# A graph kernel's attention sum: who adds the logit, and who widens the one-hots

## The chip, the cores and the metric

The kernel runs on one core of a Trainium2 chip. The metric is the device time of one execution in microseconds (us), the median of the runs. TensorE multiplies matrices, VectorE (DVE in the rows) and ScalarE (ACT) work elementwise, GpSimd (POOL) and SyncE (SP) mostly issue transfers here. Each engine takes its instructions from its own queue in order, and semaphores tie the queues together.

## The reference

Four graph layers follow each other on 3125 nodes with 256 features and 100000 edges sorted by destination; each adds its result to the node features and normalizes the rows. The change touches the second layer alone, an attention over edges:

```
h = x @ Wn.T + bn;  e = edge_attr @ We.T + be
a = leaky_relu(sum((h[src] + e) * attn), 0.01)      # one logit per edge
a = exp(a - segment_max(a, dst)[dst])
a = a / segment_sum(a, dst)[dst]
out = relu(segment_sum(h[src] * a, dst))
```

## The kernel before

Nodes lie in 25 blocks of 125. Edges are sorted into buckets by source block and destination block, cut into chunks of 128 edges and padded; eight chunks are a group. There are 146 groups (1168 chunks). For each chunk two one-hot matrices of 128 edges by 125 nodes, one for the sources and one for the destinations, have been written to device memory in bf16 by an earlier stage.

The attention sum is `phase_weighted` with tag `att`. Its steps, called blocks here, run over the 25 destination blocks d. Destinations are drawn unevenly: block 0 has 22 groups, block 1 has 10, block 2 has 9, blocks 3 to 6 have 7 each, blocks 7 and 8 have 6, block 9 has 5 and blocks 10 to 24 have 4 each. Within a block a loop runs over its groups g, and a group is worked in four parts f of two chunks:

- SyncE brings the group's bf16 one-hots into a ring of four slots (`Ring.on_sp`).
- VectorE (`attend`) turns the destination one-hots of the next group into `far` (0 where the destination fits, minus 1e30 elsewhere; L1672), and for each of the eight chunks writes `power` = min(negated max + logit, far) (L1683). `negated` is the negated segment maximum of block d, laid along the free dimension; the logit is one number per edge, so per partition.
- ScalarE (`widen`) copies the source one-hots of a part from bf16 to fp32 into `left` (L1626), waits for the part's `power`, and writes its exponential to `right` (L1630).
- TensorE (L1608) multiplies `left` and `right` of each chunk into a PSUM tile chosen by the chunk's source block. The offsets of the eight tiles are loaded from SBUF into registers by TensorE's own queue at the head of each group (L173).

`left`, `right` and `power` have one buffer per part: the next group's part waits until TensorE has read `left` and `right` (semaphores `used`) and until ScalarE has read `power` (`right_ready`). TensorE reports each part.

At the end of a block ScalarE and VectorE copy the 25 PSUM tiles to SBUF (L1645, L1705), and VectorE normalizes the rows of block d - 2 (L1765 to L1776), for which ScalarE takes one square root (L1758). TensorE multiplies the copied tiles of block d - 1 with the node features (L1579) after the groups of block d. ScalarE's function table has to hold the exponential for L1630 and the square root for L1758, so a table load (ACT_TABLE_LOAD) stands before the first exponential of block 0 and of blocks 3 to 24, and before the square roots. The compiler places these loads.

Two later stages, tags `gin` and `gou`, use the same function without attention: there VectorE multiplies the destination one-hots by an edge weight (L1694) and ScalarE only copies (L1626).

Of the kernel before, what the change touches and what calls it, by code (L numbers as in the profile page):

```python
# [7 lines left out]
ALU = mybir.AluOpType  # L8
ACT = mybir.ActivationFunctionType
AX = mybir.AxisListType  # L10
ds = bass.ds
# [5 lines left out]
P = 125  # L17
NB = N // P
EC = E // P
L = 128  # L20
BUCKETS = NB * NB
G = 8
RING = 4
PARTS = 4
W = G // PARTS
# [1478 lines left out]
def phase_weighted(nc, k, tag, by_dst, H, width, weight, make, attention=None, scratch=None):  # L1504
# [13 lines left out]
    with ctx:  # L1518
        s = Scope(nc, ctx, tag)
        ring = Ring(s, (SRC, DST))  # L1520
        lf, rf = (SRC, DST) if by_dst else (DST, SRC)
        left, right = s.sb("left", [L, PARTS, W, P]), s.sb("right", [L, PARTS, W, P])
# [4 lines left out]
        left_ready, right_ready, used = (s.steps(n, PARTS, PARTS, head=1) for n in ("left", "right", "used"))  # L1527
# [9 lines left out]
        if attention:  # L1537
            logit, negated = attention
            far, power = s.sb("far", [L, 2, G * P], bf16), s.sb("power", [L, PARTS, W, P])
            measured, powered = s.sem("measured"), s.steps("powered", PARTS, PARTS, head=1)  # L1540
        rights_read = measured if attention else right_ready.sem(PARTS - 1)

        def blocks(eng, step):
# [19 lines left out]
        with nc.Block() as block:  # L1563
# [55 lines left out]
            @block.scalar  # L1619
            def _(act):  # L1620
                def widen(g):
                    r = act.snap(g % RING, min_val=0, max_val=RING - 1)
                    act.wait_ge(ring.arrived, g + 1)
                    for f in range(PARTS):
                        used.freed(act, g, f)
                        nc.scalar.copy(left[:, f, :, :].rearrange("p c n -> p (c n)"), ring.slot(r, lf, W * f, W * f + W)  # L1626
                                       ).then_inc(left_ready.sem(f), 1)
                        if attention:
                            powered.after(act, g, f)
                            nc.scalar.activation(right[:, f, :, :], power[:, f, :, :], ACT.Exp).then_inc(right_ready.sem(f), 1)  # L1630

                def take(d):
                    act.wait_ge(summed, d + 1)
                    nc.scalar.copy(hooks["rows"](act, d), product(0)).then_inc(read, 1)  # L1634

                def step(d, h, n):
                    g0, g1 = group_range(act, k, d)
                    widen(g0)
                    if n == 2 and by_dst:
                        take(d - 2)  # L1640
                    with act.Fori(g0 + 1, g1) as g:
                        widen(g)
                    tiles_full(act, g1)
                    tiles_free(act, d, n)
                    nc.scalar.copy(T[h][:, 0:half, :], tiles_of(ps)[:, 0:half, 0:P]).then_inc(moved, 1)  # L1645
                    if n == 2 and by_dst:
                        hooks["act"](act, d - 2)

                left_ready.begin(act)
                if attention:  # L1650
                    right_ready.begin(act)
                blocks(act, step)
                act.drain().then_inc(left_ready.sem(PARTS - 1), RING)
                if by_dst:
                    for d in (NB - 2, NB - 1):
                        take(d)
                        hooks["act"](act, d)

            @block.vector
            def _(dve):  # L1660
# [12 lines left out]
                                    ALU.add, ALU.mult).then_inc(measured, 1)  # L1673

                def attend(d, g):
                    powered.freed(dve, g, PARTS - 1)
                    measure(g + 1)
                    dve.wait_ge(measured, g + 2)
                    for f in range(PARTS):
                        right_ready.freed(dve, g, f)  # L1680
                        for c in range(W):
                            q = W * f + c
                            ins = v.scalar_tensor_tensor(power[:, f, c, :], negated[:, ds(d, 1), :].rearrange("p a n -> p (a n)"),  # L1683
                                                         logit[:, ds(G * g + q, 1)],
                                                         far[:, ds(g % 2, 1), q * P:(q + 1) * P].rearrange("p a n -> p (a n)"),
                                                         ALU.add, ALU.min)
                        ins.then_inc(powered.sem(f), 1)

                def weigh(g):
                    r = dve.snap(g % RING, min_val=0, max_val=RING - 1)  # L1690
# [27 lines left out]
                hooks["start"](dve)  # L1718
                if attention:
                    powered.begin(dve)  # L1720
                    dve.sem_inc(measured, 1)
                    measure(0)
                else:
                    right_ready.begin(dve)
                blocks(dve, step)
                dve.drain().then_inc(rights_read, RING)
                if by_dst:
                    for d in (NB - 2, NB - 1):
                        hooks["dve"](dve, d)
                else:  # L1730
                    for f in range(2):
                        added.freed(dve, NB - 1, f)
                    add(NB - 1)
                    hooks["done"](dve)
# [477 lines left out]
```

## Time and profile before

| | us |
|---|---|
| median of 3 runs | 5911.24 (5909.8 to 5918.94) |
| profiled execution | 5912.06 |
| its span, first to last instruction | 5910.3 |
| attention sum, first far to last copy of tiles | 3170.0 to 3825.6 of the span |

The profile is that of the profiled execution. Busy shares are of the whole span, over stages with different limits; the attention sum is about a ninth of it. Start times in the rows count from the span's start, and the engine that a queue instruction belongs to has a q behind its name.

### The profile page before, as it was taken

How to read it: one execution, taken by the hardware profiler on the slowest of the kernel's cores; microseconds unless marked ns; L12 is line 12 of the kernel's file. 1: busy time of each engine (PE TensorE's matmuls, PEld its weight loads, DVE VectorE, ACT ScalarE, POOL GpSimd, SP SyncE). 2: the span in 40 equal slices, each digit the busy share in tenths (PEclk: the TensorE clock that was granted, in tenths of full speed). 3: DMA queues.
4: the chain of work that ended last, by engine and by line, in shares of the span. 5: the costliest groups of instructions: out<-in, count | busy, mean ns of one | idle time of the engine just before them, and what ended most of it. 6: DMA issues, size and time to landing. Idle time of an engine off the chain costs nothing. (4 is left out here: it accounts for less than half of the span.)

```text
span 5910.3 us, 111547 instructions
## 1 busy us (share of the span) xinstructions
PE 4043.8 (68%) x22847; PEld 3174.3 (54%) x22848; DVE 3126.7 (53%) x9525; ACT 1693.7 (29%) x5024; POOL 1152.8 (20%) x875
## 2 busy tenths in 40 slices
PE   6555476555599997740004889967899777887977
PEld 4333233222488876630004778847788666665466
DVE  8999865544311221137777776644433455564432
ACT  2444300011100003320004776614433333322211
POOL 2888877777000000000000000000000000000000
PEclk9999955555799995555557999989999999998999
DMA  3333355555444433332223433224333432224054
GB/s 120 103 103 103 80 154 152 153 146 157 142 136 128 136 106 96 96 92 73 71 66 114 129 108 98 92 67 148 125 108 107 137 106 89 83 73 107 5 164 132
DMA packets 344885, 651.02 MB, mean 110 GB/s; under 512 B 78356, under 2 KB 257714, under 8 KB 341687
## 3 DMA queue, kind: packets, MB, share of 16 engines
q1 hardware_dynamic: 313498, 600.57, 33.3%
q0 software_dynamic: 28064, 10.54, 2.2%
q10 hardware_dynamic: 3250, 39.06, 1.8%
q8 instruction: 30, 0.49, 0.0%
q14 instruction: 43, 0.35, 0.0%
HBM read 511.26 MB, written 137.84 MB: 110 GB/s over the span
## 5 line engine op out<-in xcount | busy, mean ns | idle before, releaser
L895 POOL DMA_INDIRECT slots<-all_B,put_index x800 | 1116.3, 1395 | 341.6 <-issue 239.5
L695 DVE TENSOR_SCALAR put_ring<-all_iota_bf,all_edges 128x125 bf16<-128x125 bf16 x2432 | 442.9, 327 | 353.8 <-PE put_ps L871 222.1
L871 PE MATMUL put_ps<-put_ring 128*125 x1168 | 330.6, 361 | 243.5 <-issue 231.5
L1457 PE MATMUL c_po<-all_A,c_T 125*125 125x256 f32 (+1 forms) x2500 | 452.8, 336 | 13.9 <-DMA c_T<-counts 13.9
L871 PEld LDWEIGHTS put_ps<-put_ring 128*125 x1168 | 210.3, 180 | 460.5 <-issue 393.6
L1457 PEld LDWEIGHTS c_po<-all_A,c_T 125*125 125x125 f32 x2500 | 394.6, 196 | 60.0 <-issue 16.7
L1608 PE MATMUL gou_ps<-gou_right,gou_left 128*125 128x125 f32 x2336 | 328.5, 302 | 118.2 <-issue 79.4
L1794 POOL DMA_DIRECT2D cat<-gin_y x25 | 13.3, 534 | 2003.7 <-ACT gin_y L1634 2003.7
L1694 DVE TENSOR_TENSOR gin_right<-gin_ring,all_edges 128x250 f32 x584 | 223.9, 418 | 306.7 <-PE gin_ps L1608 241.2
L1608 PEld LDWEIGHTS gou_ps<-gou_right,gou_left 128*125 128x125 f32 x2336 | 305.8, 211 | 138.4 <-issue 138.2
L1098 PE MATMUL max_ps<-all_ident,max_tops 128*125 128x128 f32 x25 | 5.1, 393 | 537.3 <-DVE max_tops L1064 537.3
L1608 PE MATMUL att_ps<-att_right,att_left 128*125 128x125 f32 x2336 | 301.9, 282 | 98.0 <-ACT att_right L1630 62.9
L1608 PE MATMUL gin_ps<-gin_right,gin_left 128*125 128x125 f32 x2336 | 292.9, 280 | 87.9 <-issue 84.9
L1626 ACT CAST gou_left<-gou_ring 128x250 f32 x584 | 219.5, 400 | 454.8 <-PE gou_ps L1608 421.8
L1608 PEld LDWEIGHTS att_ps<-att_right,att_left 128*125 128x125 f32 x2336 | 273.4, 190 | 122.6 <-issue 118.0
L1608 PEld LDWEIGHTS gin_ps<-gin_right,gin_left 128*125 128x125 f32 x2336 | 269.1, 190 | 107.6 <-issue 107.5
L1694 DVE TENSOR_TENSOR gou_right<-gou_ring,all_edges 128x250 f32 x584 | 227.7, 418 | 183.6 <-PE gou_ps L1608 83.0
L1683 DVE SCALAR_TENSOR_TENSOR att_power<-soft_negated,soft_logit,att_far 128x125 f32 (+1 forms) x1168 | 316.4, 344 | 4.6 <-ACT att_right L1630 4.5
L1059 DVE SCALAR_TENSOR_TENSOR max_top<-max_far,soft_logit,max_top x1168 | 318.1, 346 | 0.0
L1589 PE MATMUL gou_ps<-all_A,gou_T 125*125 (+1 forms) x1250 | 305.5, 393 | 12.2 <-DVE all_B L1667 12.2
L1098 PEld LDWEIGHTS max_ps<-all_ident,max_tops 128*125 128x125 f32 x25 | 4.9, 304 | 537.4 <-DVE max_tops L1064 537.4
L725 ACT ACTIVATE put_ps<-put_ps 125x125 f32<-125x125 f32 x800 | 204.8, 256 | 308.6 <-DVE put_hit L589 308.5
(322 smaller groups left out, 7128.8 us busy)
## 6 DMA issues: line engine op xcount, KB each, us to landing
c_T<-counts SPq DMA_DIRECT2D x375, 312.5 KB, 2.9
hot<-put_ring SPq DMA_DIRECT2D x152, 500.0 KB
att_ring<-hot SPq DMA_DIRECT2D x302, 250.0 KB, 2.7
gin_ring<-hot SPq DMA_DIRECT2D x302, 250.0 KB, 2.7
gou_ring<-hot SPq DMA_DIRECT2D x302, 250.0 KB, 2.7
all_A<-in_edge_attr_dram SPq DMA_DIRECT2D x100, 448.0 KB
counts<-all_X ACTq DMA_DIRECT2D x25, 1525.9 KB
lhs_ring<-hot SPq DMA_DIRECT2D x151, 250.0 KB, 2.6
```

What stands on the lines that cost most here:

```text
L695: ins = v.tensor_scalar(ring[:, j, field, c * P:(c + 1) * P], k["iota_bf"][:, :], word(k, G * g + c, field), None, ALU.is_equal)
L725: ins = nc.scalar.activation(pL[t][:, c, 0:P], pL[t][:, c, 0:P], ACT.Sign, accum_out=order[:, u, C // 2 * t + c:C // 2 * t + c + 1])
L871: ins = t_.matmul(ps[0:P, ds(tiles[c], P)], left, right, start=False, stop=False, skip_group_check=True)
L895: nc.gpsimd.indirect_dma_start(slots, bass.IndirectOffsetOnAxis(index[:, C * g + j:C * g + j + 1], 0), stage[:, C * g + j, :], None).then_ ...
L1059: ins = v.scalar_tensor_tensor(top(d)[:, c * P:(c + 1) * P], far[:, ds(g % 2, 1), c * P:(c + 1) * P].rearrange("p a n -> p (a n)"), logit[ ...
L1457: ins = nc.tensor.matmul(po[0:P, h, 0:width], T[0:P, PIECES * h + q, t * P:(t + 1) * P], H[:, PB * q + t, 0:width], start=(q == 0 and t == 0),
L1589: ins = t_.matmul(product(r, 2 * D)[:, q % 2 * D:q % 2 * D + D], T[h][:, q, :], row(H, d)[:, 0:width], start=True, stop=True)
L1608: ins = t_.matmul(ps[0:P, ds(four[(W * f + c) % 4], P)], left[:, f, c, :], right[:, f, c, :], start=False, stop=False, skip_group_check=True)
L1626: nc.scalar.copy(left[:, f, :, :].rearrange("p c n -> p (c n)"), ring.slot(r, lf, W * f, W * f + W)).then_inc(left_ready.sem(f), 1)
L1683: ins = v.scalar_tensor_tensor(power[:, f, c, :], negated[:, ds(d, 1), :].rearrange("p a n -> p (a n)"), logit[:, ds(G * g + q, 1)], far[: ...
L1694: v.tensor_tensor(right[:, f, :, :], ring.slot(r, rf, W * f, W * f + W).rearrange("p (c n) -> p c n", n=P), weight(G * g + W * f, W).unsqu ...
L1794: pool.dma_start(k["cat"][ds(d, 1), :, 0:D].rearrange("o p n -> (o p) n"), y[:, :]).then_inc(stored, 16)
```

## The change

VectorE no longer adds the logit. It takes min(far, negated max) for four chunks in one instruction, two instructions per group, and `powered` has two semaphores in place of four. ScalarE adds the logit as the bias of the exponential; a bias is one number per partition, so each chunk has an instruction of its own, eight per group. The fp32 copies of the source one-hots go from ScalarE to VectorE, behind the two `power` instructions of the same group. `widen` stays for the other two stages.

```
--- before.py
+++ after.py
@@ -1537,7 +1537,7 @@
         if attention:
             logit, negated = attention
             far, power = s.sb("far", [L, 2, G * P], bf16), s.sb("power", [L, PARTS, W, P])
-            measured, powered = s.sem("measured"), s.steps("powered", PARTS, PARTS, head=1)
+            measured, powered = s.sem("measured"), s.steps("powered", 2, 2, head=1)
         rights_read = measured if attention else right_ready.sem(PARTS - 1)
 
         def blocks(eng, step):
@@ -1625,9 +1625,16 @@
                         used.freed(act, g, f)
                         nc.scalar.copy(left[:, f, :, :].rearrange("p c n -> p (c n)"), ring.slot(r, lf, W * f, W * f + W)
                                        ).then_inc(left_ready.sem(f), 1)
-                        if attention:
-                            powered.after(act, g, f)
-                            nc.scalar.activation(right[:, f, :, :], power[:, f, :, :], ACT.Exp).then_inc(right_ready.sem(f), 1)
+
+                def exponents(g):
+                    for f in range(PARTS):
+                        used.freed(act, g, f)
+                        if f % 2 == 0:
+                            powered.after(act, g, f // 2)
+                        for c in range(W):
+                            ins = nc.scalar.activation(right[:, f, c, :], power[:, f, c, :], ACT.Exp,
+                                                       bias=logit[:, ds(G * g + W * f + c, 1)])
+                        ins.then_inc(right_ready.sem(f), 1)
 
                 def take(d):
                     act.wait_ge(summed, d + 1)
@@ -1635,22 +1642,22 @@
 
                 def step(d, h, n):
                     g0, g1 = group_range(act, k, d)
-                    widen(g0)
+                    turn = exponents if attention else widen
+                    turn(g0)
                     if n == 2 and by_dst:
                         take(d - 2)
                     with act.Fori(g0 + 1, g1) as g:
-                        widen(g)
+                        turn(g)
                     tiles_full(act, g1)
                     tiles_free(act, d, n)
                     nc.scalar.copy(T[h][:, 0:half, :], tiles_of(ps)[:, 0:half, 0:P]).then_inc(moved, 1)
                     if n == 2 and by_dst:
                         hooks["act"](act, d - 2)
 
-                left_ready.begin(act)
-                if attention:
-                    right_ready.begin(act)
+                (right_ready if attention else left_ready).begin(act)
                 blocks(act, step)
-                act.drain().then_inc(left_ready.sem(PARTS - 1), RING)
+                if not attention:
+                    act.drain().then_inc(left_ready.sem(PARTS - 1), RING)
                 if by_dst:
                     for d in (NB - 2, NB - 1):
                         take(d)
@@ -1673,18 +1680,22 @@
                                     ALU.add, ALU.mult).then_inc(measured, 1)
 
                 def attend(d, g):
-                    powered.freed(dve, g, PARTS - 1)
+                    r = dve.snap(g % RING, min_val=0, max_val=RING - 1)
+                    powered.freed(dve, g, 1)
                     measure(g + 1)
                     dve.wait_ge(measured, g + 2)
+                    for h in range(2):
+                        for f in (2 * h, 2 * h + 1):
+                            right_ready.freed(dve, g, f)
+                        half = 4 * P
+                        v.tensor_tensor(power[:, 2 * h:2 * h + 2, :, :].rearrange("p f c n -> p (f c) n"),
+                                        far[:, ds(g % 2, 1), half * h:half * h + half].rearrange("p a (c n) -> p (a c) n", n=P),
+                                        negated[:, ds(d, 1), :].to_broadcast([L, 4, P]), ALU.min
+                                        ).then_inc(powered.sem(h), 1)
                     for f in range(PARTS):
-                        right_ready.freed(dve, g, f)
-                        for c in range(W):
-                            q = W * f + c
-                            ins = v.scalar_tensor_tensor(power[:, f, c, :], negated[:, ds(d, 1), :].rearrange("p a n -> p (a n)"),
-                                                         logit[:, ds(G * g + q, 1)],
-                                                         far[:, ds(g % 2, 1), q * P:(q + 1) * P].rearrange("p a n -> p (a n)"),
-                                                         ALU.add, ALU.min)
-                        ins.then_inc(powered.sem(f), 1)
+                        used.freed(dve, g, f)
+                        v.tensor_copy(left[:, f, :, :].rearrange("p c n -> p (c n)"), ring.slot(r, lf, W * f, W * f + W)
+                                      ).then_inc(left_ready.sem(f), 1)
 
                 def weigh(g):
                     r = dve.snap(g % RING, min_val=0, max_val=RING - 1)
@@ -1718,12 +1729,15 @@
                 hooks["start"](dve)
                 if attention:
                     powered.begin(dve)
+                    left_ready.begin(dve)
                     dve.sem_inc(measured, 1)
                     measure(0)
                 else:
                     right_ready.begin(dve)
                 blocks(dve, step)
                 dve.drain().then_inc(rights_read, RING)
+                if attention:
+                    dve.drain().then_inc(left_ready.sem(PARTS - 1), RING)
                 if by_dst:
                     for d in (NB - 2, NB - 1):
                         hooks["dve"](dve, d)
```

What this does to ScalarE's queue, first at the head of a block that has a table load in front of its exponentials (in the unrolled loop body). Semaphores are shown by the names that their numbers had first: cnt_counted, cnt_hot, cnt_fields_out and cnt_blocks_out are `used` of parts 0 to 3; cnt_filled is `powered` of part 0 before, and of the first half of the group after. ISA and REGISTER_ALU are register work of the queue. Before:

```order
L1623 REGISTER_ALU
L1626 ISA [waits cnt_counted,att_arrived]
L1626 COPY att_left<-att_ring 128x250
L80 REGISTER_ALU
L1630 ACT_TABLE_LOAD
L1630 ACTIVATE att_right<-att_power 128x250 [waits cnt_filled]
L1626 ISA [waits cnt_hot]
L1626 COPY att_left<-att_ring 128x250
```

And after, at the same place:

```order
L80 REGISTER_ALU [waits cnt_counted]
L1635 ISA [waits cnt_filled]
L1635 ACT_TABLE_LOAD
L1635 ACTIVATE att_right<-att_power,soft_logit 128x125
L1635 ISA
L1635 ACTIVATE att_right<-att_power,soft_logit 128x125
L1635 ISA [waits cnt_hot]
L1635 ACTIVATE att_right<-att_power,soft_logit 128x125
```

The copies are gone, and the wait for `powered`, which the exponential itself carried behind the table load, is now carried by the register instruction that works out the bias's address, in front of the table load.

VectorE's loop over the groups before, from the loop's head (cnt_raw_in is `powered` of part 3; cnt_prefixed, cnt_grouped, cnt_summed and cnt_m5ed are `right_ready` of parts 0 to 3; cnt_stored is `measured`):

```order
L1671 REGISTER_ALU [waits cnt_raw_in]
L1672 ISA [waits att_arrived]
L1672 ISA
L1672 TENSOR_SCALAR att_far<-att_ring 128x1000
L1683 ISA [waits cnt_prefixed,cnt_stored]
L1683 REGISTER_ALU
L1683 SCALAR_TENSOR_TENSOR att_power<-soft_negated,soft_logit,att_far 128x125
L1683 ISA
L1683 SCALAR_TENSOR_TENSOR att_power<-soft_negated,soft_logit,att_far 128x125
```

And after:

```order
L1678 REGISTER_ALU [waits cnt_consts]
L1679 ISA [waits att_arrived]
L1679 ISA
L1679 TENSOR_SCALAR att_far<-att_ring 128x1000
L1691 ISA [waits cnt_grouped,cnt_prefixed,cnt_stored]
L1691 TENSOR_TENSOR att_power<-att_far,soft_negated 128x500
L1691 ISA [waits cnt_m5ed,cnt_summed]
L1691 TENSOR_TENSOR att_power<-att_far,soft_negated 128x500
L1697 ISA [waits cnt_counted]
L1697 COPY att_left<-att_ring 128x250
L1697 ISA [waits cnt_hot]
L1697 COPY att_left<-att_ring 128x250
```

Eight instructions have become two with twice the waits each, and the copies stand behind both, each with a wait for TensorE's `used` that this loop did not have before. TensorE's queue is the same in both programs but for line numbers.

## Rows read from the trace of the kernel before

**Rows 1.** Page, busy time by engine, whole span

```profile
PE 4043.8 (68%) x22847; PEld 3174.3 (54%) x22848; DVE 3126.7 (53%) x9525; ACT 1693.7 (29%) x5024; POOL 1152.8 (20%) x875
```

**Rows 2.** Timeline, TensorE, attention's block 0: start, length, engine, line, work [idle before]

```profile
3204.71 2.03 PE L1608 MATMUL att_ps<-att_right,att_left 128*125 128x125 f32 x16 [0.93 <-ACT att_right L1630]
3207.72 2.00 PE L1608 MATMUL att_ps<-att_right,att_left 128*125 128x125 f32 x16 [0.99 <-ACT att_right L1630]
```

**Rows 3.** Timeline, TensorE, stage gin, its first block

```profile
4009.73 2.00 PE L1608 MATMUL gin_ps<-gin_right,gin_left 128*125 128x125 f32 x16 [0.89 <-issue]
4012.58 2.00 PE L1608 MATMUL gin_ps<-gin_right,gin_left 128*125 128x125 f32 x16 [0.85 <-issue]
```

**Rows 4.** By line, stage gin: count | busy us, mean ns | idle

```profile
L1694 DVE TENSOR_TENSOR gin_right<-gin_ring,all_edges 128x250 f32 x552 | 211.3, 418 | 293.0 <-PE gin_ps L1608 233.2 <-SPq L215 46.7 <-issue 10.9
```

**Rows 5.** TensorE's queue in the attention, L173: ns min/median/max

```profile
L173 PEldq TENSOR_LOAD <-all_tile_at x146: 587/592/608, 3169.0 to 3820.5; - x146
```

**Rows 6.** Timeline, all engines, block 19 from its table load on

```profile
3703.34 1.28 ACT L1630 ACT_TABLE_LOAD   x1
...
3704.52 0.42 DVE L1672 TENSOR_SCALAR att_far<-att_ring  x1 [2.59 <-issue]
3704.94 2.17 DVE L1683 SCALAR_TENSOR_TENSOR att_power<-soft_negated,soft_logit,att_far 128x125 f32 x8
3705.58 0.41 ACT L1630 ACTIVATE att_right<-att_power 128x250 f32<-128x250 f32 x1 [0.96 <-DVE att_power L1683]
...
3707.40 0.41 ACT L1630 ACTIVATE att_right<-att_power 128x250 f32<-128x250 f32 x1
3707.56 0.42 DVE L1672 TENSOR_SCALAR att_far<-att_ring  x1 [0.46 <-DVE att_power L1683]
...
3707.62 1.99 PE L1608 MATMUL att_ps<-att_right,att_left 128*125 128x125 f32 x16
...
3709.82 2.15 PE L1608 MATMUL att_ps<-att_right,att_left 128*125 128x125 f32 x16 [0.21 <-issue]
...
3710.63 0.41 ACT L1630 ACTIVATE att_right<-att_power 128x250 f32<-128x250 f32 x1
...
3712.93 2.01 PE L1608 MATMUL att_ps<-att_right,att_left 128*125 128x125 f32 x16 [0.96 <-ACT att_right L1630]
...
3715.80 2.00 PE L1608 MATMUL att_ps<-att_right,att_left 128*125 128x125 f32 x16 [0.86 <-ACT att_right L1630]
```

**Rows 7.** Timeline, block 20, three of its rows

```profile
3725.23 0.42 DVE L1672 TENSOR_SCALAR att_far<-att_ring  x1 [2.21 <-issue]
...
3728.10 0.41 ACT L1630 ACTIVATE att_right<-att_power 128x250 f32<-128x250 f32 x1
...
3734.12 2.00 PE L1608 MATMUL att_ps<-att_right,att_left 128*125 128x125 f32 x16 [0.96 <-issue]
```

**Rows 8.** By line, kernel's wide VectorE instructions, whole span

```profile
L1667 DVE TENSOR_TENSOR all_B<-all_B,gou_ps 125x512 f32<-125x512 f32 x300 | 203.8, 686 | 74.7 <-PE gou_ps L1589 74.6
```

**Rows 9.** Source L360: a cast in SBUF on VectorE, 800 elements, ns min/median/max

```profile
L360 DVE CAST cnt_sbf<-all_A x1: 577/577/577, 20.2 to 20.2; 125x800 bf16<-125x800 f32 x1
```

**Rows 10.** By line, in the attention's window: ScalarE and its table loads

```profile
L1630 ACT ACTIVATE att_right<-att_power 128x250 f32<-128x250 f32 x584 | 238.4, 408 | 52.4 <-DVE att_power L1683 51.9
L1630 ACT ACT_TABLE_LOAD x23 | 29.5, 1283 | 0.4
```

**Rows 11.** By line, whole span: ScalarE with a bias per partition, then two without

```profile
L1383 ACT ACTIVATE c_dt<-c_pd,c_b 128x125 f32<-128x125 f32 x25 | 9.2, 367 | 35.5 <-PE c_pd L1366 35.5
L1378 ACT COPY c_ht<-c_pt 128x125 f32<-128x125 f32 x25 | 6.6, 265 | 80.5 <-PE c_pt L1359 80.5
L1302 ACT COPY c_xt<-c_pt 128x250 f32<-128x250 f32 x50 | 18.4, 368 | 319.9 <-PE c_pt L1286 319.9
```

**Rows 12.** Timeline, ScalarE, an instruction with a bias per partition and the next one

```profile
400.70 0.29 ACT L732 ACTIVATE all_B<-put_dot,ord_becol 125x8 f32 x1
400.89 0.33 ACT L718 CAST put_theirs<-put_ps 25x225 bf16<-25x225 f32 x1
```

## The prediction

> **What bounds the kernel now.** The page's busy times come first: no engine is busy throughout, TensorE at 68% and VectorE at 53% of the span [rows 1], so the stage has to be read by itself. The attention sum runs from 3170 to 3826 us, and the timeline of TensorE inside it shows two regimes.
>
> In block 0 groups begin 3.01 us apart, and each wait ends with ScalarE's exponential [rows 2]. That is VectorE's pace: its loop takes 3.04 us, from one `far` at 3704.52 to the next at 3707.56 [rows 6]. ScalarE waits for `power` there.
>
> In the short blocks the pace is another. The last two groups of block 19 begin 2.87 us apart, 2.00 us of matmuls and 0.86 idle [rows 6]. Stage `gin` is the control: the same TensorE loop, a VectorE that does four 0.42 us instructions per group [rows 4], and still 2.85 us per group with 0.85 to 0.89 idle put down to "issue" [rows 3]. TensorE's queue loads eight tile offsets at the head of each group, 0.59 us each time [rows 5], and does register work and a branch around it, with few matmuls queued ahead. So about 2.87 us is what TensorE's own queue needs for a group, and faster VectorE or ScalarE can't lower it. The most that the steady pace can give is 0.14 us per group, in blocks 0 and 1 alone.
>
> What is left is the head of each block. While TensorE spends 11 us on the product of the block before, the other two prepare the first group. In block 19 TensorE starts it at 3707.62, and the last part's exponential, begun at 3707.40, ends at 3707.81 [rows 6]: nothing to spare. The next group's last part ends at 3711.04 and TensorE's following group begins at 3712.93, 1.89 us later [rows 6]. That delay is TensorE's queue again: it must pass the last part's wait before it can load the next offsets. Hence a late last part of the first group is paid in full.
>
> **The change part by part.**
>
> *ScalarE per group.* Before, four copies and four exponentials: from 3705.58 to 3707.40 are three parts, 0.607 each, 2.43 us per group [rows 6]. After, eight exponentials of half the size. A PSUM copy of 250 elements takes 0.368 us, of 125 0.265: 0.10 less; a bias per partition costs 0.10 more, 0.367 against 0.265 [rows 11]. So each takes about 0.41 - 0.10 + 0.10 = 0.41 us [rows 10, 11]. The one instruction with such a bias that has a close follower lasts 0.29 and is followed after 0.19 [rows 12], an overlap of 0.10; I take a pitch of 0.305, 2.44 us per group. The other end is no overlap, 0.40, 3.2 us per group. Below 0.27 nothing speaks for.
>
> *VectorE per group.* `far` stays at 0.42. A two-operand instruction takes 0.418 for 250 elements [rows 4] and 0.686 for 512 with PSUM [rows 8], so 0.67 for 500. Eight `power` instructions take 2.17 in all [rows 6]; two now take about 0.67 + 0.59, since followers overlap by 0.08. A copy of 250 to fp32 is not in the trace. Its ends are 0.42, the 250-element product's, and 0.16, the part of that which doesn't grow with length (0.418 less 250 times 1.02 ns, the slope between 0.418 and 0.686). Nearest is a cast of 800 in 0.577 [rows 9], hence (0.577 - 0.16) / 800 = 0.52 ns per element: 0.29 us, pitch 0.21. Sum: 0.42 + 1.18 + 0.84 = 2.44, and 0.2 for the loop's register work, about 2.65; with the 0.46 idle that now stands before `far` [rows 6] 2.9, with copies at 0.42 3.15. I take 2.65, below TensorE's 2.87.
>
> *New waits.* The copies wait for `used`, and behind them stand the next group's `far` and `power`. At TensorE's pace part 3 of a group is freed 2.1 us after its start; copy, `far`, half a `power` bring the next-but-one group's first exponentials to about 4.5, needed at 5.6. Covered by 1 us; if VectorE needs over 2.87 the cover is gone.
>
> *The table load.* This is the step that counts. Before, the load ran at 3703.34, under VectorE's work, and the exponential alone waited [rows 6]. Now the wait for `powered` sits on the register instruction in front of the load, so 1.28 us [rows 10] start only when the first half of `power` is done. For block 19: `far` 3704.52, + 0.42, + 0.67, + 0.1 for the wait and register work, + 1.28, + 7 x 0.305, + 0.40 = 3709.53 for the last exponential, where 3707.81 stood. With 1.89 the second group begins at 3711.42, not 3709.82: 1.60 late. Its own last part, held back by ScalarE before (3.11 to the third group), no longer is, so the third begins 2.87 later at 3714.29 against 3712.93: 1.36 late, and the rest keeps that. The other kind of block (the two alternate, the loop being unrolled by two) goes likewise: 3725.23 + 5.01 = 3730.24 for the last exponential, before 3728.10 + 0.41; third group at 3730.24 + 1.89 + 2.87 = 3735.00 against 3734.12 [rows 7]: 0.88 late. Mean 1.12, times 22 blocks (3 to 24): + 24.6 us.
>
> The trace of before bounds what a load costs beyond its 1.28: an exponential began 2.24 us after a load's start [rows 6], so at most 0.96 more. I take 0, the end nearest to the row of the load itself; the other end is 23 x 0.96 = 22 us. The Trainium skill, "ScalarE: Activation LUTs", section "What ACT_TABLE_LOAD costs", puts a switch at 1283 ns and a drain of about 1380, some 2.66 us. The 1283 agrees with the row; 2.66 doesn't fit the 2.24. By that page the sum would be 23 x 1.38 = 32 us higher.
>
> *Blocks 0 and 1.* The last exponential of the first group comes 0.42 + 0.67 + 0.1 + 2.14 + 0.40 = 3.73 after `far`, before 3.29 (3707.81 - 3704.52): + 0.44 each, and block 0 has a load, + 1.28: + 2.2. Their pace falls from 3.01 to 2.87 on 28 of 32 groups: - 3.9. Block 2 has no load and its start is under the product of the block before: 0.
>
> Sum: 24.6 + 2.2 - 3.9 = + 22.9. The profiled execution took 5912.06, the median is 0.8 lower: 5935.
>
> **The rivals.**
> - The load has a tail that the old order hid. For: no row has an exponential straight behind a load. Against: 2.24. It gives up to 5935 + 22 = 5957. (The drain of the Trainium skill's page above is this mechanism; its own figure would give 5967.)
> - VectorE becomes the bound, its copies running at the product's rate: 3.15 a group, 0.28 more on the 96 groups that are not the first two of a block: + 27, 5962. Against: rows 9. For: the two types are swapped there.
> - ScalarE's biased exponentials don't overlap: last part 0.7 later in 24 blocks, + 16, and 3.2 per group, 0.33 on 96, + 32: 5983. Against: rows 12.
> - The load runs ahead after all and the change does no more than trade work. Then the last part is 0.44 late: 0.32 less 0.24 in a block like 19, about 0.4 early in the other, so 11 x (0.08 - 0.4) = - 3.5, with blocks 0 and 1 at - 3: 5906. Against: the order of the queue.
> - Not slower: the 0.86 idle of TensorE is no queue limit but a wait that sooner data would end, and groups fall to VectorE's 2.65. That is 0.22 to 0.26 on 96 groups, - 21 to - 25, which cancels the load: 5910 to 5914. It decides from a pace under 2.75. Against: `gin` at 2.85 with both engines light.
>
> **How the numbers follow.** Chances: forecast 0.64 (own range 5924 to 5947), load's tail 0.12, VectorE 0.09, no overlap 0.04, load ahead 0.08, TensorE not the limit 0.03. About 0.2%, 12 us, is what a measurement can tell from no change. Below 5899 lies a tail of the last two, 0.03; within 12 us the rest of them and the low edge of the forecast, 0.12; above 5923, 0.85. The range 5918 to 5965 leaves out those two and the highest, some 0.17.
>
> **What would show it.** Right: in blocks 3 to 24 the Exp table load begins after the first 500-element `power` has ended, the first group's matmuls are stretched by waits for ScalarE, and later groups stay 2.85 to 2.89 apart, in block 0 too. Copies of about 0.29 us and exponentials 0.31 apart. Wrong: a load that still ends before `power`; groups closer than 2.8; or VectorE busy without a gap in block 0 with groups over 3 us apart.

## The result and the profile after

The change makes the kernel slower: 5941.03 us, the median of 7 runs (lowest 5930.01), against 5911.47 for the kernel before (7 runs), a ratio of 1.0044, interval 1.0032 to 1.0056. The forecast was 5935. The profiled execution took 5944.66 (span 5943.0) against 5912.06. One of the seven runs took 7108.03 at a mean granted clock of 0.615, where the other six had 0.823 to 0.827; the ratio leaves it out.

A stage is measured below from the first to the last instruction that touches one of its tiles. By that the attention sum took 680.9 us before (3168.7 to 3849.7) and 702.4 after (3181.2 to 3883.6): 21.5 more, where the working had 22.9. The other 8 us of the difference of medians lie outside the code that was changed; they are taken up with the last experiments.

The page's busy line after, where [rows 1] had the one of before: VectorE has 292 instructions and 11 us less, ScalarE 19 us less, and yet the span is longer. Busy time didn't decide.

```profile
PE 4052.6 (68%) x22847; PEld 3179.4 (53%) x22848; DVE 3115.6 (52%) x9233; ACT 1674.7 (28%) x5024; POOL 1152.5 (19%) x875
```

The view by line, attention's window after (line, engine, work, count | busy us, mean ns | idle before and who ended it):

```profile
L1635 ACT ACTIVATE att_right<-att_power,soft_logit 128x125 f32<-128x125 f32 x1168 | 354.7, 387 | 54.9 <-DVE att_power L1691 53.6 <-PE att_ps L1608 0.6
...
L1691 DVE TENSOR_TENSOR att_power<-att_far,soft_negated 128x500 f32 x210 | 135.4, 677 | 40.7 <-ACT att_right L1635 36.2 <-DVE att_far L1679 0.4
L1697 DVE CAST att_left<-att_ring 128x250 f32 x584 | 129.4, 283 | 6.9 <-PE att_ps L1608 6.5
...
L1635 ACT ACT_TABLE_LOAD x23 | 29.5, 1283 | 156.9 <-DVE att_power L1691 156.9
```

The last row is the change in one line. In [rows 10] the table load had 0.4 us of idle time in front of it: ScalarE went straight into it. Now ScalarE stands 156.9 us in front of its 23 loads, waiting for `power`.

Block 19 after, in three timelines that answer to [rows 6]: ScalarE first, then VectorE, then TensorE (start, length, engine, line, work, how many in a run [idle before and releaser]).

```profile
3733.35 1.28 ACT L1635 ACT_TABLE_LOAD   x1 [4.43 <-DVE att_power L1691]
3734.64 2.43 ACT L1635 ACTIVATE att_right<-att_power,soft_logit 128x125 f32<-128x125 f32 x8
...
3737.24 2.42 ACT L1635 ACTIVATE att_right<-att_power,soft_logit 128x125 f32<-128x125 f32 x8
```

```profile
3732.15 0.42 DVE L1679 TENSOR_SCALAR att_far<-att_ring  x1 [2.59 <-issue]
3732.56 1.27 DVE L1691 TENSOR_TENSOR att_power<-att_far,soft_negated 128x500 f32 x2
3733.75 0.88 DVE L1697 CAST att_left<-att_ring 128x250 f32 x4
...
3737.88 0.88 DVE L1697 CAST att_left<-att_ring 128x250 f32 x4
```

```profile
3735.58 2.43 PE L1608 MATMUL att_ps<-att_right,att_left 128*125 128x125 f32 x16
3739.00 2.00 PE L1608 MATMUL att_ps<-att_right,att_left 128*125 128x125 f32 x16 [0.99 <-DVE att_left L1697]
3741.83 2.00 PE L1608 MATMUL att_ps<-att_right,att_left 128*125 128x125 f32 x16 [0.83 <-issue]
3744.69 2.00 PE L1608 MATMUL att_ps<-att_right,att_left 128*125 128x125 f32 x16 [0.85 <-ACT att_right L1635]
```

Read them against `far`. Before, the load began 1.18 ahead of `far`; now it begins 1.20 behind it, when the first `power` is done. The last exponential of the first group ends 4.92 behind `far` (3734.64 + 2.43), where it ended 3.29 behind it. TensorE's first group, which took 1.99, is drawn out to 2.43, and its second begins 3.42 after the first, where it was 2.2. From there on the groups are 2.83 and 2.86 apart. From one copy of the tiles to the next the block is 1.25 longer than before, and block 20, the other kind, is 0.81 longer.

TensorE in block 0 after, where [rows 2] showed 3.01 from group to group:

```profile
3218.63 2.00 PE L1608 MATMUL att_ps<-att_right,att_left 128*125 128x125 f32 x16 [0.83 <-issue]
3221.49 2.00 PE L1608 MATMUL att_ps<-att_right,att_left 128*125 128x125 f32 x16 [0.86 <-ACT att_right L1635]
3224.33 2.00 PE L1608 MATMUL att_ps<-att_right,att_left 128*125 128x125 f32 x16 [0.83 <-issue]
```

They are 2.84 to 2.86 apart: the pace is the one that `gin` had in [rows 3].

### The profile page after: what moved, and what is told of

Its sections match the earlier page's. It is cut to its first block and busy times, and to the rows that moved or that the text cites. A ratio compares the mean times of both kernels' runs of the same rounds, so it can differ in the third digit from the quotient of the medians.

```text
span 5943.0 us, 111648 instructions
## 1 busy us (share of the span) xinstructions
PE 4052.6 (68%) x22847; PEld 3179.4 (53%) x22848; DVE 3115.6 (52%) x9233; ACT 1674.7 (28%) x5024; POOL 1152.5 (19%) x875
## 5 line engine op out<-in xcount | busy, mean ns | idle before, releaser
L695 DVE TENSOR_SCALAR put_ring<-all_iota_bf,all_edges 128x125 bf16<-128x125 bf16 x2432 | 443.9, 321 | 364.1 <-PE put_ps L871 292.8
L1635 ACT ACTIVATE att_right<-att_power,soft_logit 128x125 f32<-128x125 f32 x1168 | 354.7, 387 | 54.9 <-DVE att_power L1691 53.6
```

The lines of the kernel that those rows point to most:

```text
L695: ins = v.tensor_scalar(ring[:, j, field, c * P:(c + 1) * P], k["iota_bf"][:, :], word(k, G * g + c, field), None, ALU.is_equal)
L1635: ins = nc.scalar.activation(right[:, f, c, :], power[:, f, c, :], ACT.Exp, bias=logit[:, ds(G * g + W * f + c, 1)])
```

## The experiments

The theory: the load, pushed behind the wait for `power`, is what costs, and TensorE's queue holds the pace at 2.87, so the faster loops of the other engines buy nearly nothing. The rivals: the new loops themselves cost (VectorE's copies wait for TensorE, and `far` and `power` stand behind them), or the pace is not the queue's.

**The load ahead of the wait.** In the changed kernel a first exponential of one column, which waits for nothing, is put in front of each block's first group; the load then belongs to it.

```
                     turn = exponents if attention else widen
+                    if attention:
+                        nc.scalar.activation(first[:, :], logit[:, 0:1], ACT.Exp)
                     turn(g0)
```

> The changed kernel with one more instruction: at the head of each block ScalarE takes the exponential of one logit per partition into a spare column, so that the table load stands ahead of the wait for power. If the load behind the wait is the cause: the last exponential of a block's first group ends about 3.6 us after far, not 4.9 to 5.05; the second group begins 2.2 to 2.5 us after the first, not 3.4; the attention stage (first instruction to last of its tiles) falls from 702.4 to about 676 us, a little under the 680.9 of the kernel before. If the copies on VectorE or the biased exponentials are the cause, the stage stays at 697 or more.

5917.92 (10 runs), ratio 1.0009 (0.9999 to 1.0018); the stage took 687.4, where 676 was expected. So moving the load ahead gives back 15.0 of the 21.5, and 6.5 remain that the theory doesn't have. Block 20 of this kernel shows them; ScalarE, VectorE, TensorE:

```profile
3728.21 1.28 ACT L1648 ACT_TABLE_LOAD   x1 [0.97 <-issue]
...
3731.34 2.43 ACT L1636 ACTIVATE att_right<-att_power,soft_logit 128x125 f32<-128x125 f32 x8 [1.63 <-DVE att_power L1694]
...
3734.46 2.43 ACT L1636 ACTIVATE att_right<-att_power,soft_logit 128x125 f32<-128x125 f32 x8 [0.44 <-PE att_ps L1609]
3737.93 2.43 ACT L1636 ACTIVATE att_right<-att_power,soft_logit 128x125 f32<-128x125 f32 x8 [1.05 <-DVE att_power L1694]
```

```profile
3729.98 0.42 DVE L1682 TENSOR_SCALAR att_far<-att_ring  x1 [2.09 <-issue]
...
3734.57 1.43 DVE L1700 CAST att_left<-att_ring 128x250 f32 x4
3736.60 0.42 DVE L1682 TENSOR_SCALAR att_far<-att_ring  x1 [0.60 <-issue]
3737.12 1.27 DVE L1694 TENSOR_TENSOR att_power<-att_far,soft_negated 128x500 f32 x2
```

```profile
3733.57 4.24 PE L1609 MATMUL att_ps<-att_right,att_left 128*125 128x125 f32 x32
3738.86 2.43 PE L1609 MATMUL att_ps<-att_right,att_left 128*125 128x125 f32 x16 [1.04 <-ACT att_right L1636]
3742.28 2.01 PE L1609 MATMUL att_ps<-att_right,att_left 128*125 128x125 f32 x16 [0.98 <-DVE att_left L1700]
```

The load now runs under VectorE's work, and the first exponential comes 1.36 after `far` (2.49 in block 19 of the changed kernel). But the four copies for the second group take 1.43, not 0.88: three of them wait until TensorE, in its first group since 3733.57, has read the part. The loop's next round, `far` and then the `power` of the third group, stands behind them and begins at 3736.60; ScalarE waits 1.05 for that `power`; TensorE's third group is drawn out to 2.43, and the fourth is late. In block 19 of the changed kernel the same copies find their buffers already read (3737.88, 0.88 for all four), because there the load has made the group late. The two costs lie over each other.

**The old kernel with the load behind the wait.** One line, in the kernel before: ScalarE waits for the first `power` at the head of a block's first group, ahead of its copy and of the load.

```
-                def widen(g):
+                def widen(g, late=False):
+                    if late:
+                        powered.after(act, g, 0)
...
-                    widen(g0)
+                    widen(g0, late=bool(attention))
```

> The kernel before with one wait moved: in the first group of each block ScalarE waits for power of part 0 at the head, so that the first copy and the table load stand behind it. Nothing else of the change is in it. If the load behind the wait is the cause: the last exponential of the first group ends about 4.8 us after far, not 3.28, blocks 3 to 24 grow by 1.0 to 1.3 us each and the attention stage from 680.9 to about 706. If the cause is the copies on VectorE or the bias, the stage stays within 8 us of 680.9 (only the first copy is late, 0.3 us per block).

5939.39 (5 runs), ratio 1.0042 (1.0028 to 1.0056), the stage 710.8 (706 expected): 29.9 more than before, by the position of the load and of one copy alone. Blocks 1 and 2, which have the moved wait and copy but no load, are as long as before (33.27 for 33.29, 35.50 for 35.55); blocks 3 to 24 are 1.1 to 1.6 longer each. In those the copy stands in front of the load and takes 0.42 of the delay (3728.29 to 3728.71 in block 20), so some 9 of the 29.9 may be the copy's; the run doesn't part the two. Block 20, ScalarE and TensorE:

```profile
3728.71 1.28 ACT L1632 ACT_TABLE_LOAD   x1
3730.00 0.41 ACT L1632 ACTIVATE att_right<-att_power 128x250 f32<-128x250 f32 x1
...
3731.81 0.41 ACT L1632 ACTIVATE att_right<-att_power 128x250 f32<-128x250 f32 x1
```

```profile
3730.65 2.50 PE L1608 MATMUL att_ps<-att_right,att_left 128*125 128x125 f32 x16 [0.46 <-ACT att_right L1632]
3734.14 2.00 PE L1608 MATMUL att_ps<-att_right,att_left 128*125 128x125 f32 x16 [0.99 <-issue]
```

The picture of the changed kernel's blocks, without any of its other edits. The last exponential ends at 3732.22, and the second group begins 1.92 later, as in [rows 6] (1.89) and in the changed kernel (1.93). The delay is the same here, where no copy of VectorE's is in play, so the `att_left` that the row of the changed kernel names as the releaser didn't cause it. An exponential begins 1.29 after the load's start, in both kernels: no tail.

**TensorE without its offsets, load ahead.**

```
-                        at.load(g)
+                        if not attention:
+                            at.load(g)
```

> The kernel of the run with the load ahead, in which the attention leaves out the loads of the tile offsets: all groups use the first group's eight tiles, and the tiles are zeroed over their whole width. If TensorE's queue sets the 2.85 us per group, groups come at VectorE's pace, about 2.65, or 2.3 if VectorE is faster than I think; the stage falls under 660. If the pace is set by VectorE, ScalarE or the waits between them, groups stay 2.8 to 2.9 apart.

The attention leaves out the loads: every group uses the first group's eight tiles. 5931.24 (one run), the stage 700.0, where under 660 was expected. TensorE in block 0:

```profile
3214.29 2.43 PE L1615 MATMUL att_ps<-att_right,att_left 128*125 128x125 f32 x16 [0.63 <-ACT att_right L1644]
3217.02 2.09 PE L1615 MATMUL att_ps<-att_right,att_left 128*125 128x125 f32 x16 [0.29 <-DVE att_left L1708]
```

With the offsets gone the groups are 2.72 apart, and what TensorE waits for are the other engines, which now wait for each other: in two groups ScalarE stands 0.64 in front of a `power`, and VectorE 0.39 for a `right`. So the queue's work was what held 2.86, and the loop of the other two is next, 0.14 behind it. The queue's own instructions (waits, register work, branch, load) say the same: in block 0 of the changed kernel they follow each other through a whole group, 3221.40 to 3224.23, with no gap over 0.12. The stage as a whole tells nothing about the pace: this kernel also makes the seven short zeroing matmuls of a block seven of 512 columns, which delay its first group.

**The offsets loaded sooner.** The changed kernel, with the next group's offsets loaded in the middle of a group, in all stages that use this loop.

```
+                    at.load(g0)
                     with pe.Fori(g0, g1) as g:
-                        at.load(g)
                         for f in range(PARTS):
...
+                            if W * f == 4:
+                                at.load(g + 1)
```

> The changed kernel with the tile offsets of the next group loaded by TensorE's queue before the waits of part 2, not at the head of the next group. If the queue has to pass the last part's wait before it loads, and works without a pause otherwise: the second group of a block begins about 0.6 us sooner, the attention stage falls by 13 us to about 689, and later groups stay 2.83 to 2.9 apart, since the queue does as much work per group as before. If the 0.86 us idle of a group is the wait for the load alone, groups come at 2.65 or less and the stage falls by over 30 us; gin and gou gain too.

It got slower, where the stage was expected at 689: 6015.92 (4 runs), ratio 1.0175 (1.0158 to 1.0192), the stage 738.3. TensorE in block 0:

```profile
3212.58 2.48 PE L1610 MATMUL att_ps<-att_right,att_left 128*125 128x125 f32 x16 [0.54 <-issue]
3215.66 2.40 PE L1610 MATMUL att_ps<-att_right,att_left 128*125 128x125 f32 x16 [0.61 <-issue]
```

The idle time between groups fell from 0.86 to about 0.58, but the matmuls were drawn out from 2.00 to 2.4 and more: 3.08 between these two, a median of 3.04 in block 0. The load was not hidden by its new place. `gin` and the following stage, whose other engines are light, lost 27.6 and 17.9. Why it got slower by 0.18 a group is only in part known: the queue's instructions in a round of the loop add up to 1.65, not 1.59, and in the group that begins at 3212.58 the queue also stands some 0.2 in front of a wait in its middle. So this run doesn't show that the sum of the queue's work alone sets the pace.

**The changed kernel again**, unchanged, beside three more:

> The changed kernel once more. Its attention stage was 702.4 us, 21.5 over before, while the whole was 30 over; the slot stage ahead of it (tag put), which the change does not touch, took 1458.0 instead of 1445.7. If that belongs to the program, put takes 1456 to 1460 again; if it varies from execution to execution, put takes something between 1445 and 1458, and the attention 702 again.

5940.58 (4 runs) against 5914.87 (15 runs of before), ratio 1.0040 (1.0025 to 1.0056). The attention took 703.2, as in the first execution. The stage that took 12.3 more in the first, `put` (1445.7 before, 1458.0 after), took 1447.6 here with the same code. 25.7 between the medians, 22.3 in the attention: the 3.4 left over is small beside the 17 us by which the runs of before differ among themselves (5906.22 to 5923.27). In `put` VectorE's L695 waits for TensorE 222.1 us before, 292.8 after and 249.2 in this execution. What sets that in an execution stays open; the same code gave both times, so it isn't the change.

**The copies on GpSimd, load ahead.** Nothing of VectorE's loop then waits for TensorE's `used`.

```
-                    for f in range(PARTS):                 # VectorE, attend
-                        used.freed(dve, g, f)
-                        v.tensor_copy(left[...], ring.slot(...)).then_inc(left_ready.sem(f), 1)
...
+                        pool.wait_ge(ring.arrived, g + 1)  # GpSimd, a loop over all groups
+                        for f in range(PARTS):
+                            used.freed(pool, g, f)
+                            nc.gpsimd.tensor_copy(left[...], ring.slot(...)).then_inc(left_ready.sem(f), 1)
```

> The kernel of the run with the load ahead, with the fp32 copies of the source one-hots on GpSimd, which is idle in this stage. That run's stage stayed 6.5 us above the kernel before, with far of the third group held behind copies that wait for used. If this new wait in VectorE's queue is what is left, far no longer stands behind used, groups after the second come 2.85 to 2.9 apart and the stage falls from 687.4 to about 675, under the 680.9 of before. If what is left is the later first power or the biased exponentials, it stays at 684 or more. A copy on GpSimd may take up to 0.7 us before it sets the pace; slower ones would put the stage over 690.

5908.88 (11 runs), ratio 0.9991 (0.9982 to 1.0000); the stage took 676.6, 10.8 less than with the copies on VectorE and 4.3 less than before. Block 20, ScalarE and TensorE:

```profile
3737.19 4.92 ACT L1636 ACTIVATE att_right<-att_power,soft_logit 128x125 f32<-128x125 f32 x16 [0.49 <-PE att_ps L1609]
```

```profile
3736.30 4.24 PE L1609 MATMUL att_ps<-att_right,att_left 128*125 128x125 f32 x32
3741.50 2.00 PE L1609 MATMUL att_ps<-att_right,att_left 128*125 128x125 f32 x16 [0.95 <-issue]
3744.36 2.01 PE L1609 MATMUL att_ps<-att_right,att_left 128*125 128x125 f32 x16 [0.86 <-issue]
```

ScalarE goes through two groups without a gap where it waited 1.05, the third group's matmuls are not drawn out, and the fourth begins 8.06 after the first, not 8.71. The copies' place in VectorE's queue was the rest of the cost. The run takes their waits and their 0.88 away together and doesn't part the two.

**The two halves of the change.** The bias alone, with the load ahead and the copies left on ScalarE (the loop of `exponents` gets the copy back); and the copies alone, moved in the kernel before to the end of VectorE's `attend`.

> The run with the load ahead, but the copies stay on ScalarE: the logit as bias and the wide power alone. ScalarE then has eight exponentials at 0.29 and four copies at 0.29 to 0.3 per group, 3.5 us: groups 3.5 apart, the stage about 60 us longer than with the copies on VectorE, 745 to 755. If the biased exponentials were free beside the copies, groups would stay at 2.87 and the stage under 690.

> The kernel before with the copies of the source one-hots moved to VectorE behind the eight power instructions, nothing else; the table load stays ahead of the wait. VectorE has 0.42 + 8 x 0.26 + 4 x 0.2 and 0.2 to 0.4 of register work, 3.5 to 3.7 us: groups 3.6 apart, the stage 745 to 765. If VectorE's copies fitted beside power, groups would stay at 3.0 and the stage under 690.

Bias alone: 6008.26 (one run), stage 776.0, over the expectation. In block 0 a part of ScalarE's work takes 0.88, four of them 3.5:

```profile
3221.14 0.68 ACT L1640 ACTIVATE att_right<-att_power,soft_logit 128x125 f32<-128x125 f32 x2
...
3222.03 0.69 ACT L1640 ACTIVATE att_right<-att_power,soft_logit 128x125 f32<-128x125 f32 x2
```

Copies alone: 5953.59 (one run), stage 723.0, under the expectation of 745 to 765. VectorE in block 0:

```profile
3219.93 0.41 DVE L1672 TENSOR_SCALAR att_far<-att_ring  x1
...
3222.34 0.87 DVE L1691 CAST att_left<-att_ring 128x250 f32 x4
3223.13 0.40 DVE L1672 TENSOR_SCALAR att_far<-att_ring  x1
```

The loop takes 3.20, not 3.6: the 0.46 idle that stood before `far` [rows 6] is gone, the copies fill it. In one run each, neither half is worth anything alone. The bias overloads ScalarE unless the copies leave it, and the copies overload VectorE unless the eight `power` instructions become two.

**By halves.** If TensorE's queue sets the pace, fewer waits in it should lower it. The GpSimd kernel, with its copies in two instructions of 500 elements and TensorE waiting for `left` twice a group instead of four times; and the same for `right` too.

```
+            left_ready = s.steps("lefts", 2, 2, head=1)
...
-                            left_ready.after(pe, g, f)
+                            if f % 2 == 0:
+                                left_ready.after(pe, g, f // 2)
```

> The kernel of the run with the copies on GpSimd, whose copies now take two parts at a time: TensorE's queue waits for left twice per group, not four times. Between two matmul parts the queue spends 0.1 us on such a wait, so if its work sets the 2.86 us, groups come 2.65 apart and the stage falls from 676.6 to about 655, the whole to about 5888. If not the number of waits but data sets the pace, groups stay at 2.85 or, with copies of 500 elements on GpSimd too coarse, get longer.

> The same, with right reported by halves too: four waits per group fewer than in the run with copies on GpSimd. By the queue's work groups would come at 2.45; ScalarE's eight exponentials take 2.35 and now wait for halves, so I expect 2.5 to 2.6, the stage about 645 and the whole about 5878. If the coarser hand-over costs more than the waits give, it is slower than the run with left alone by halves.

`left` by halves: 5895.33 (6 runs), ratio 0.9969 (0.9957 to 0.9981) against 5914.38 of before (18 runs; this run and the next were on another chip than the experiments above), stage 663.4, where 655 was expected. It beats both kernels. Block 20, TensorE:

```profile
3725.71 1.99 PE L1613 MATMUL att_ps<-att_right,att_left 128*125 128x125 f32 x16
3728.11 2.00 PE L1613 MATMUL att_ps<-att_right,att_left 128*125 128x125 f32 x16 [0.41 <-POOL att_left L1759]
3730.80 2.00 PE L1613 MATMUL att_ps<-att_right,att_left 128*125 128x125 f32 x16 [0.68 <-POOL att_left L1759]
3733.47 2.00 PE L1613 MATMUL att_ps<-att_right,att_left 128*125 128x125 f32 x16 [0.67 <-POOL att_left L1759]
```

2.67 to 2.69 apart, and 2.62 to 2.71 in block 0: some 0.2 less for two waits less. Behind such a wait the queue's next instruction begins 0.106 after it, so two are 0.21. In blocks like 19, though, the groups are 2.80 and 2.81 apart; there the queue stands some 0.17 in front of a wait, put down to GpSimd's copy, which now takes 500 elements at a time. That GpSimd's wider copies have no other part in the gain was not tried by itself. With `right` by halves too it was 5906.63 (12 runs), 0.9988 (0.9979 to 0.9996), stage 676.1 where 645 was expected: a miss. The second group of its block 20 is drawn out and the third begins 3.09 after it:

```profile
3725.98 2.34 PE L1615 MATMUL att_ps<-att_right,att_left 128*125 128x125 f32 x16 [0.40 <-POOL att_left L1761]
3729.07 2.00 PE L1615 MATMUL att_ps<-att_right,att_left 128*125 128x125 f32 x16 [0.75 <-ACT att_right L1642]
```

TensorE now waits for four exponentials where it waited for two, and at a block's head, where ScalarE is just ahead, the matmuls pay for that. In the later groups of block 0 the pace is 2.73 to 2.75, not below that of `left` alone, and the wait that ends last is the one for ScalarE: the queue no longer sets it. That this is all of the 12.7 between the two kernels was not tried by itself.

## Why the prediction was right, point by point

- *The table load.* Right, and the step that counted. The last exponential was put at 5.01 behind `far` in both kinds of block and ended 4.92 and 5.05 behind it; the second group was to begin 1.89 later and began 1.93 later; the blocks of four groups were to be 1.36 and 0.88 longer and are 1.25 and 0.81 longer. Load ahead and load behind, in the new code and (with one copy) in the old, show it is the load.
- *The load's tail.* Nothing, as taken: the first exponential begins 1.29 after the load's start. The Trainium skill, "ScalarE: Activation LUTs", section "What ACT_TABLE_LOAD costs", has a drain of about 1380 ns beside the load's 1283; the 1283 is in the rows here, the drain is in none of them.
- *ScalarE.* Eight exponentials take 2.43 from the first start to the last end, where the working had 7 x 0.305 + 0.40 = 2.53; one takes 0.387, not 0.41, at a pitch of (2.43 - 0.38) / 7 = 0.29.
- *VectorE.* Two `power` 1.27 and four copies 0.88, of 0.283 each (0.29 predicted); an unblocked loop, `far` to `far`, takes 2.4 to 2.5 (3732.15 to 3734.54 after, 3729.98 to 3732.50 with the load ahead), not 2.65. It stays below TensorE's pace; in the run without offsets it and ScalarE, each waiting for the other, come to 2.72, only 0.14 below.
- *TensorE's pace.* 2.84 to 2.86 in block 0, as `gin` had it. That it is the queue's work is shown by taking some away: 2.72 without the load, some 2.66 with two waits less.
- *New waits, "covered by 1 us".* This holds where the load makes the second group late: in block 19 of the changed kernel the third group's first exponential begins 4.58 after TensorE's first group (3740.16 - 3735.58; 4.5 predicted) and the group 6.25 after it. It fails elsewhere, in the changed kernel too, in blocks 0 and 1. Block 0, VectorE, ScalarE, TensorE:

```profile
3192.35 0.29 DVE L1697 CAST att_left<-att_ring 128x250 f32 x1 [0.55 <-PE att_ps L1608]
3193.15 0.42 DVE L1679 TENSOR_SCALAR att_far<-att_ring  x1 [0.51 <-issue]
...
3194.30 2.43 ACT L1635 ACTIVATE att_right<-att_power,soft_logit 128x125 f32<-128x125 f32 x8 [1.26 <-DVE att_power L1691]
...
3195.22 2.43 PE L1608 MATMUL att_ps<-att_right,att_left 128*125 128x125 f32 x16 [0.27 <-ACT att_right L1635]
3198.63 2.00 PE L1608 MATMUL att_ps<-att_right,att_left 128*125 128x125 f32 x16 [0.97 <-DVE att_left L1697]
```

  A copy waits for TensorE, the `power` behind it is late, the third group is drawn out, and the fourth begins 3.41 after it, where before it was 3.01 and with the copies on GpSimd 2.89. With the load ahead it is so in the short blocks too. Two things in the working were wrong there. At the head of block 20 of that run the second group follows the first after 2.13, not 2.87, so the third is due at 5.0. And it is the last exponential that counts for the group behind it: it ends at 6.79, and by the 1.9 that TensorE's queue takes from there the fourth group begins at 8.71, not at 5.0 + 2.86 = 7.86. Over the stage the copies' place costs 10.8 us in that run.
- *The sum.* By the blocks' lengths, blocks 3 to 24 are 21.4 longer, where 24.6 stood: the last fifteen by 0.68 to 1.26 each, blocks 3 to 9 by 0.73 to 1.11. Blocks 0 and 1 were to gain 1.7 and gained 0.2: the pace fell to 2.86 as predicted, but the wait above, which the sum has at nothing, took most of that back. The two misses have opposite signs, so the agreement of the total, 21.5 and 22.9, is in part luck. The rival in which the load runs ahead was set at 5906, 6.5 below the profiled execution of before, and came out 6.5 above it in the stage, by the same wait. The load and one copy cost 29.9 in the old code; in the new code moving the load ahead gave back only 15.0, since the delay by the copies, 10.8, then shows. The price of the load in the sum was right only for a kernel in which that second delay hides behind the first.
- *The whole.* 5935 against 5941: about 1.4 too much in the attention, and some 3 to 8 us of `put` and the rest that belong to no step. The 5935 stands on the profiled 5912.06; on the median, 0.8 lower, it is 5934.

## What to carry to other kernels

When an operand's address comes from a register, look in the instruction order for what the wait has moved to: here it went to the register instruction, and a table load behind it that had cost nothing was paid 23 times. An early activation of the same function that waits for nothing takes it back. A cost that is hidden by another delay isn't gone: price each alone, and check at the head of a loop, where its rounds follow closer than in the middle, when the last piece is ready and not the first. Where a stream of small matmuls runs with a gap put down to "issue", count what its queue does per round: taking two waits out, with the copies on GpSimd, was worth more here (13.2 us of the stage) than making two other engines faster.

## What the runs showed of the hardware

- TensorE's queue takes 2.86 us for a group of 16 matmuls that last 2.00, with the eight-register load (0.59), a branch and its waits; two waits less made it 2.62 to 2.71 where no other engine was late, no load 2.72 with the other engines then the bound.
- From a last exponential's end to the first matmul of the following group 1.89 to 1.93 us went by in three kernels, where TensorE waited for it.
- A copy from bf16 to fp32 of 250 elements took VectorE 0.283 us, GpSimd 0.396, and GpSimd 0.605 for 500.
- Beside GpSimd's copies some of VectorE's instructions got longer: `far` 0.60 in place of 0.42 (at 3737.68 of the GpSimd kernel), a `power` of 500 elements 0.83 in place of 0.68 (at 3739.82). The medians beside a copy stay at 0.42 and 0.68. VectorE had 0.45 of idle time a group there, so this didn't set the pace.
